# Accumulating DMAs for six of a head's eight softmax-sum additions

### What does this kernel compute?

```python
# hidden_states (4, 512, 1024), traces (4, 1601, 1024); 32 query heads, 8 key/value heads of width 32
def _lora_linear(x, W, A, B):
    return x @ W + SCALING * (x @ A @ B)
q = _lora_linear(hidden_states, Wq, Aq, Bq)     # -> (b, 32, 512, 32)
k = _lora_linear(traces, Wk, Ak, Bk)            # -> (b, 8, 1601, 32), each head used by 4 query heads
v = _lora_linear(traces, Wv, Av, Bv)
scores = jnp.einsum('bhqd,bhtd->bhqt', q, k) / jnp.sqrt(jnp.asarray(HD, q.dtype))
attn = jax.nn.softmax(scores, axis=-1)
context = jnp.einsum('bhqt,bhtd->bhqd', attn, v)
out = _lora_linear(context, Wo, Ao, Bo)
return hidden_states + out
```

### Which lines change?

The runs become (1, 2, 5, 7, 9) and (3, 4, 6, 8, 10). GpSimd adds tiles 2 and 4 itself; for tiles 5 to 10 it issues a DMA from `probs` onto `run_sum` (both in SBUF, 128 partitions x 4 KB, 512 KB) that adds as it writes. The DMAs of one run wait for each other, those of the two runs alternate. The blocks are now tile 0 at slot 10, tiles 11 and 12 at slot 13, both runs at slot 15. `summed(n, tile)` replaces the count that others wait for. `WO_PLACE` moves where two parts of Wo are put in `probs`' buffers in the last head, from tiles 4 to 7 to tiles 1 to 4. Nothing else of the kernel is touched.

```diff
--- before.py
+++ after.py
@@ -66,19 +66,32 @@
 KEY_ORDER = (NT - 1, *range(NT - 1))
 EXTRA_PAIRS = (0, 2, 10)
 assert NT + len(EXTRA_PAIRS) == PAIRS
-RUNS = ((1, 2, 3), (4, 5, 6), (7, 8, 9))
-SINGLES = (0, 10, 11, 12)
-ADDS = sum(len(r) - 1 for r in RUNS)
-ADDED_AT = {t: sum(len(x) - 1 for x in RUNS[:j]) + max(i, 1) for j, r in enumerate(RUNS) for i, t in enumerate(r)}
+RUNS = ((1, 2, 5, 7, 9), (3, 4, 6, 8, 10))
+SINGLES = (0, 11, 12)
+BY_DMA = (5, 6, 7, 8, 9, 10)
+ADD_ORDER = ((0, 2), (1, 4), (0, 5), (1, 6), (0, 7), (1, 8), (0, 9), (1, 10))
+ADDS = sum(t not in BY_DMA for _, t in ADD_ORDER)
+MOVES = [sum(t in BY_DMA for t in r) for r in RUNS]
+SUMMED = {t for r in RUNS for t in r}
+
+
+def added_up_to(tile):
+
+    run = next(j for j, r in enumerate(RUNS) if tile in r)
+    tile = max(tile, RUNS[run][1])
+    if tile in BY_DMA:
+        return "moved", run, 16 * (1 + sum(t in BY_DMA for r, t in ADD_ORDER[:ADD_ORDER.index((run, tile))] if r == run))
+    return "added", run, 1 + sum(t not in BY_DMA for _, t in ADD_ORDER[:ADD_ORDER.index((run, tile))])
+
 
 CONTEXTS = {4: (0, 1, 2), 6: (3, 4), 8: (5, 6), 10: (7, 8), 12: (9, 10), NT: (11, 12)}
-BLOCKS = {9: ((None, 0), (0, None)), 12: ((1, None),), NT: ((None, 10), (None, 11), (None, 12)), NT + 2: ((2, None),)}
+BLOCKS = {10: ((None, 0),), NT: ((None, 11), (None, 12)), NT + 2: ((0, None), (1, None))}
 BLOCK_ORDER = [block for at in sorted(BLOCKS) for block in BLOCKS[at]]
 RUN_BLOCK = {run: i for i, (run, _) in enumerate(BLOCK_ORDER) if run is not None}
 SINGLE_BLOCK = {tile: i for i, (_, tile) in enumerate(BLOCK_ORDER) if tile is not None}
 NB = len(BLOCK_ORDER)
 assert [t for at in sorted(CONTEXTS) for t in CONTEXTS[at]] == list(range(NT))
-assert sorted([*ADDED_AT, *SINGLES]) == list(range(NT)) and sorted(SINGLE_BLOCK) == sorted(SINGLES)
+assert sorted([*SUMMED, *SINGLES]) == list(range(NT)) and sorted(SINGLE_BLOCK) == sorted(SINGLES)
 assert sorted(RUN_BLOCK) == list(range(len(RUNS)))
 
 COPY_SLOT = 2
@@ -94,7 +107,7 @@
 WO_EARLY = 3
 WO_AT = {3: (6, 8), 4: (6, 10), 5: (6, 12), 6: (7, 12), 7: (7, 12)}
 UN = QT * (H // BANK)
-WO_PLACE = 4
+WO_PLACE = 1
 
 O_TILES = 5
 O_EARLY = [(k, u) for k in range(O_TILES) for u in range(UN)]
@@ -244,7 +257,7 @@
         first_ready, first_read = sem("first_ready"), sem("first_read")
         neg_ready, neg_turned, neg_stacked = sem("neg_ready"), sem("neg_turned"), sem("neg_stacked")
         second_ready, exp_done = sem("second_ready"), sem("exp_done")
-        added = sem("added")
+        added, moved = sem("added"), [sem(f"moved{j}") for j in range(len(RUNS))]
         denom_done, recip_done = sem("denom_done"), sem("recip_done")
         context_done, context_copied = sem("context_done"), sem("context_copied")
         attn_done, attn_hi, attn_lo = sem("attn_done"), sem("attn_hi"), sem("attn_lo")
@@ -272,6 +285,13 @@
         def exps(n, t):
 
             return n * TILES + (t + 1) * HALVES
+
+        def summed(n, tile):
+
+            how, run, count = added_up_to(tile)
+            if how == "moved":
+                return moved[run], n * MOVES[run] * 16 + count
+            return added, n * ADDS + count
 
         def out_tile(t, u):
             qt, nn = divmod(u, H // BANK)
@@ -418,22 +438,24 @@
             for i in range(V_FIRST, NT - 1):
                 add_values(i)
 
-            def add_run(n, j):
+            def add_tile(n, j, tile):
                 run = RUNS[j]
-                if n >= 1:
+                i = run.index(tile)
+                if i == 1 and n >= 1:
                     pool.wait_ge(denom_done, (n - 1) * NB + RUN_BLOCK[j] + 1)
-                for i in range(1, len(run)):
-                    count = n * ADDS + ADDED_AT[run[i]]
-                    pool.wait_ge(exp_done, exps(n, run[i]))
-                    if i > 1:
-                        pool.wait_ge(added, count - 1)
+                pool.wait_ge(exp_done, exps(n, tile))
+                if i > 1:
+                    pool.wait_ge(*summed(n, run[i - 1]))
+                if tile in BY_DMA:
+                    nc.gpsimd.dma_start(run_sum[:, j, :], probs[:, tile, :], accum_op=ALU.add).then_inc(moved[j], 16)
+                else:
                     nc.gpsimd.tensor_tensor(run_sum[:, j, :], probs[:, run[0], :] if i == 1 else run_sum[:, j, :],
-                                            probs[:, run[i], :], ALU.add).then_inc(added, 1)
+                                            probs[:, tile, :], ALU.add).then_inc(added, 1)
 
             for n in range(NKV):
-                for j in range(len(RUNS)):
-                    add_run(n, j)
-                    if (n, j) == (0, 0):
+                for i, (j, tile) in enumerate(ADD_ORDER):
+                    add_tile(n, j, tile)
+                    if (n, i) == (0, 1):
                         add_values(NT - 1)
 
         @block.scalar
@@ -513,7 +535,8 @@
                 if j >= 6:
 
                     act.wait_ge(context_done, WO_AT[j][0] * NT + WO_PLACE + 4)
-                    act.wait_ge(added, WO_AT[j][0] * ADDS + ADDED_AT[WO_PLACE + 3])
+                    for tile in range(WO_PLACE, WO_PLACE + 4):
+                        act.wait_ge(*summed(WO_AT[j][0], tile))
                 nc.scalar.activation(wo_parts[j][:, 0, :], wo_raw_of(j), ACT.Copy).then_inc(wo_hi, 1)
 
             for k in range(KT):
@@ -551,8 +574,8 @@
                 if n >= 1:
 
                     act.wait_ge(context_done, (n - 1) * NT + t + 1)
-                    if t in ADDED_AT:
-                        act.wait_ge(added, (n - 1) * ADDS + ADDED_AT[t])
+                    if t in SUMMED:
+                        act.wait_ge(*summed(n - 1, t))
                     else:
                         act.wait_ge(denom_done, (n - 1) * NB + SINGLE_BLOCK[t] + 1)
                 for h in range(HALVES):
@@ -941,7 +964,7 @@
                     pe.wait_ge(exp_done, exps(n, tile))
                     source, rows = probs[:, tile], rows_of(KEY_ORDER[tile])
                 else:
-                    pe.wait_ge(added, n * ADDS + ADDED_AT[RUNS[run][-1]])
+                    pe.wait_ge(*summed(n, RUNS[run][-1]))
                     source, rows = run_sum[:, run], P
                 for h in range(GH):
                     last = nc.tensor.matmul(denom_ps[h * HD:(h + 1) * HD, :], ones[0:rows, :],
```

### Where does the old version spend its time?

One profiled execution on the slowest core, in us unless ns is written; L12 is line 12 of the kernel. 1 busy time (PEld: TensorE's weight loads), 2 busy tenths in 40 slices (PEclk: granted clock), 3 DMA queues, 4 the chain that ended last, 5 costly groups with the idle time before them and its releaser, 6 DMA issues.

```text
span 337.8 us, 6268 instructions; the slowest of 8 cores (334.3 to 337.8 us)
## 1 busy us (share of the span) xinstructions
PE 321.5 (95%) x2532; PEld 230.8 (68%) x2532; DVE 218.0 (65%) x287; ACT 191.8 (57%) x368; POOL 138.4 (41%) x76
## 2 busy tenths in 40 slices
PE   2979989999979999999999999999999999999996
PEld 2979878999969986565556555555565566566664
DVE  1479891406939997658868868868778775421143
ACT  4385672418721147747857847766766658856510
POOL 2000421011500116917908809729539449358300
PEclk9999999999999999999999999999999999999999
DMA  6997969997091000040050040040160000410033
GB/s 158 283 314 216 245 160 260 246 261 209 12 237 35 0 2 0 2 120 3 0 122 4 0 122 0 21 104 0 49 197 2 2 0 3 136 52 0 2 127 124
DMA packets 18029, 32.32 MB, mean 96 GB/s; under 512 B 2256, under 2 KB 11984, under 8 KB 18000
## 3 DMA queue, kind: packets, MB, share of 16 engines
q1 hardware_dynamic: 18000, 31.92, 35.4%
HBM read 23.82 MB, written 3.15 MB: 80 GB/s over the span
## 4 chain that ended last, share of the span: by engine, by line
PE 81%; DMA 9%; DVE 3%; ACT 2%; POOL 2%; SPq 1%; issue 1%; POOLq 0%
PE bank L919 17%; PE first L906 16%; PE bank L933 16%; PE bank L947 8%; PE first L968 7%; DMA wq_raw<-in_wq 5%; PE bank L828 4%; PE bank L818 4%; PE first L828 3%; PE bank L830 2%; DMA k_stack<-keys 2%; POOL chunk L406 2%; DMA ctx_raw<-in_ctxT 2%; PE first L818 2%; PE first L830 1%; DVE chunk L611 1%
## 5 line engine op out<-in xcount | busy, mean ns | idle before, releaser
L680 DVE TENSOR_REDUCE part_max<-first 128x1 f32<-128x804 f32 x128 | 123.4, 986 | 38.8 <-PE first L906 37.5
L561 ACT ACTIVATE probs<-bank 128x512 f32<-128x512 f32 (+1 forms) x208 | 111.1, 599 | 60.1 <-PE bank L919 58.0
L430 POOL TENSOR_TENSOR run_sum<-probs 128x1024 f32<-128x1024 f32 x24 | 58.2, 2426 | 71.3 <-ACT probs L561 71.2
L919 PE MATMUL bank<-q_stack,k_stack 128*128 128x512 f32 (+1 forms) x208 | 79.7, 421 | 0.0
L906 PE MATMUL first<-k_stack,q_stack 96*128 96x402 f32 x256 | 71.1, 359 | 2.6 <-DMA k_stack<-keys 2.4
L430 POOL TENSOR_TENSOR run_sum<-run_sum,probs 128x1024 f32<-128x1024 f32 x24 | 58.0, 2418 | 3.4
L906 PEld LDWEIGHTS first<-k_stack,q_stack 96*128 96x128 f32 x256 | 44.5, 189 | 19.8 <-issue 7.6
L933 PE MATMUL bank<-probs,values 128*32 128x256 f32 (+1 forms) x832 | 57.3, 386 | 0.0
L919 PEld LDWEIGHTS bank<-q_stack,k_stack 128*128 128x128 f32 (+1 forms) x208 | 35.2, 185 | 23.7 <-issue 14.8
L933 PEld LDWEIGHTS bank<-probs,values 128*32 128x32 f32 (+1 forms) x832 | 21.0, 109 | 26.5 <-ACT probs L561 10.4
L788 PE MATMUL first<-x_parts,chunk 128*128 128x256 f32 x192 | 27.6, 304 | 8.4 <-ACT chunk L450 6.1
(11 more groups left out here) (82 smaller groups left out, 327.8 us busy)
## 6 DMA issues: line engine op xcount, KB each, us to landing
k_stack<-keys SPq DMA_DIRECT2D x24, 201.0 KB, 3.7
wq_raw<-in_wq SPq DMA_DIRECT2D x7, 512.0 KB, 9.1
ctx_raw<-in_ctxT SPq DMA_DIRECT2D x16, 192.0 KB, 7.8
q_stack<-q_scr SPq DMA_DIRECT2D x24, 128.0 KB, 2.8
wo_raw<-in_wo SPq DMA_DIRECT2D x5, 512.0 KB, 3.8
wq_raw<-in_wkv SPq DMA_DIRECT2D x8, 256.0 KB, 5.6
ctx_raw<-in_ctxT SPq DMA_DIRECT2D x16, 128.0 KB, 5.4
q_scr<-queries SPq DMA_DIRECT2D x4, 512.0 KB, 8.1
```

The source lines that it names most:

```text
L430: nc.gpsimd.tensor_tensor(run_sum[:, j, :], probs[:, run[0], :] if i == 1 else run_sum[:, j, :], probs[:, run[i], :], ALU.add).then_inc(ad ...
L561: nc.scalar.activation(probs[0:rows, t, h * BANK:(h + 1) * BANK], second[j % NSB][0:rows, :], ACT.Exp, scale=SCALE).then_inc(exp_done, 1)
L680: nc.vector.tensor_reduce(part_max[:, u, half:half + 1], first[:, 2 * half:2 * half + 2, 0:CH], AX.XY, ALU.max).then_inc(first_read, 1)
L919: nc.tensor.matmul(second[j % NSB][0:rows_of(kt), :], k_stack[n % NS][:, kt * P:kt * P + rows_of(kt)], q_stack[n % NS][:, h * BANK:(h + 1) ...
```

### What were the times without the change?

| | before |
|---|---|
| time, median of 3 runs | 340.06 us (339.53 to 340.54) |
| profiled execution | 339.57 us |
| its span, slowest core | 337.8 us (cores 334.3 to 337.8) |
| PE busy | 321.5 us, 95% |
| DVE busy | 218.0 us, 65% |
| ACT busy | 191.8 us, 57% |
| POOL busy | 138.4 us, 41% |
| DMA | 32.32 MB, mean 96 GB/s |

### What did the forecast say?

The prediction took TensorE, gapless at full clock in the eight heads, as the bound. The time before less 7.7 us for the removed products, with no wait added for the DMAs, gave 332.8 us, range 331 to 346.

### Faster or slower?

New time over old: 1.1491, so slower.

The kernel after the change takes 391.16 us (median of 4 runs, 390.31 to 392.37) against 340.30 us before (339.53 to 340.68): ratio 1.1491, 95% interval 1.1449 to 1.1533. The profiled execution took 391.06 us.

The account below looks back on a forecast made before the run.

Parts of the forecast that it names:

- The gain: TensorE in the eight heads: two products with ones fewer per head save 6.9 to 9.1 us, taken as 7.7.
- The limit: Chain of tiles 6, 8 and 10 in each head: about 16 us of room, some 5.4 us per DMA, issue included.
- The length of one DMA alone: Accumulating DMA of 512 KB onto the run sum: 4 to 5.5 us expected, 5.5 being 3.8 plus 1.7.
- The step that failed: Chains of three DMAs per head: at 4 to 5.5 us per DMA the sums are ready, or nearly, when read.
- the other DMA traffic: DMA queues in a head: called small, 25 us x 0.17.
- strongest way to a slower kernel: Each head's end: DMA 7 us, chain 21 instead of 16, TensorE waits 4.5 us, about 368 us; slower overall had 0.32.

### Why was the prediction wrong?

**The main cause.** The change made the kernel 51 us slower because its accumulating DMAs land too late. TensorE stops in all eight heads until the two run sums are there, and in seven of them its clock is at 1.2 GHz for some microseconds afterwards. With the same DMAs as plain copies, in the same schedule, the kernel took 333.4 us instead of 391.16 (its sums are then incomplete); with all additions back on GpSimd and the new order of blocks kept, 337.26 us. In the profiled executions the copying kernel and the changed one differ by 57.7 us of span (331.6 and 389.3). Waits for run sums are 40.6 us of it, and 18.2 us are the longer busy time of the same 2404 matmuls (315.9 and 334.1 us); these two give 58.8. Against them stand the 6.2 us of span that the plain copies kept below the kernel before (337.8 to 331.6).

**The gain: real, but below its range.** The prediction put the two products with ones that leave each head at 6.9 to 9.1 us and took 7.7. With the DMAs made harmless 6.2 us of span came through, 6.8 us by the times (340.24 to 333.4, one execution).

**The limit: right.** It said that two chains of three DMAs decide, and that one DMA may take 5.4 us at most. With only one chain of three DMAs a head and no other additions beside it, they landed in 4.8 us in the median. In the three heads in which the last one took 4.5 to 6.3 us TensorE did not stop; in the five in which it took 7.4 to 7.9 it stopped for 1.5 to 2.4 us, and the kernel took 348.05 us.

**The length of one DMA alone: right.** It expected 4 to 5.5 us: 3.8 us for a plain transfer, read off a load from HBM, and up to 1.7 us because the destination has to be read as well. A lone one lands in 4.5 to 4.9 us, a plain copy of the same 512 KB in 3.1, so both terms were somewhat large. The time that it holds all 16 engines doubles, from 1.35 to 2.87 us. Whether the reading or the adding takes the extra time no run separates. The Trainium skill, "DMA: Bandwidth & Descriptors", section "Anatomy of one DMA — SWDGE (gpsimd) path", gives 2.0 us + bytes / 436e3 us for a DMA issued by GpSimd; an estimate by it is 3.2 us for 512 KB. The trace of the plain copies agrees (3.1 us); the accumulating ones are slower than that.

**The step that failed: one DMA's time was used for two chains beside the loads.** The prediction priced each link of a chain at the 4 to 5.5 us of a DMA by itself. It called the other DMA traffic small, by the mean of 17% over a head, and did not count that the two chains run at once. The 16 engines are shared: six times 2.87 us is 17 us of them per head, and the loads come in a burst just when the last DMA of each chain runs. So in the head that ends at 252.9 us the three DMAs of the later chain took 6.23, 5.59 and 9.69 us where 5.4 was the limit, and the chain 22.6 us where there was room for 16. That the loads are a part of it: released three slots later they brought the kernel from 391.16 to 364.73 us, and in the one head of the changed kernel that has no loads beside its chains TensorE waited 1.7 us in all, where the others with loads of queries and keys have 5.4 to 7.3. That the second chain is a part of it: a chain by itself lands in 4.8 us in the median instead of 6.2, and without the other chain's DMAs the kernel took 348.05 us (that run leaves three additions per head out). Each of the two alone costs a stop of 1.5 to 2.4 us in these heads; together they cost about three times that.

**What was left out: the clock.** The prediction's strongest way to a slower kernel had a DMA of 7 us, a stop of 4.5 us per head and 368 us. This mechanism came true: the three DMAs just named take 7.2 us in the mean, and the waits are 40.6 us over eight heads, 5.1 each. But the 18 us of slower matmuls were in neither branch; with the longer waits they make up the distance from 368 to 391 us. After the stop at 214 us the clock was 0.50 from 219 to 225 us while TensorE was working nearly all the time.

**The range and the chances.** The prediction was 332.8 us, in a range of 331 to 346, and it gave faster a chance of 0.63. The range assumed that a late sum costs only what it is late by. A chain estimated at up to 5.5 us per DMA against a limit of 5.4 had no slack, and a miss can recur in all eight heads.

### What carries over to other kernels?

When work moves from an engine to DMAs, count the time in which they hold the DMA engines, all of them that are in flight at once with the loads of that very stretch, and not the landing of one alone: here an accumulating DMA within SBUF held the 16 engines twice as long as a plain one. A chain whose links wait for each other has to meet its reader with slack in the worst slot, and a missed reader on TensorE costs the wait and, in most heads here, slower matmuls after it. The cheap first trial is to keep the new schedule and leave the additions where they were: that alone gave 0.9913 of the time before.

### What was not expected of the hardware?

A product of VectorE with both inputs in SBUF (`attn`, 128x256 in f32) takes 0.42 us by itself, but a median of 2.1 us in the kernel before, 2.0 with all additions on GpSimd and 2.8 with one chain on GpSimd, where GpSimd's additions of 2.4 to 2.7 us run at the same time. With the one chain this was followed by five stops of TensorE, 8.3 us in all and 1.7 at most, and much of the 364 us comes from there: with these three additions left out altogether it was 348. The Trainium skill, "SBUF — State Buffer", section "Who interferes with whom", says that a VectorE instruction with two inputs in SBUF contends with a GpSimd instruction that reads SBUF; these traces agree. It is also the likely reason, argued and not tried by itself, why all additions on GpSimd gave 337.26 us and the plain copies 333.4: TensorE's waits for VectorE, 4.1 us in the first, are absent in the second.

A short stop was enough for the clock. In the kernel with one chain of DMAs and GpSimd's additions beside it, the granted clock was 0.62 over the 9 us after 1.67 us of idle time. In the kernel with the one chain alone it was 0.57 over 8 us after a stop of 1.55 us, and 1.00 after stops of 1.50 and 1.82 us. So the length of the stop alone does not decide it; what does stays open.

Issuing an accumulating DMA kept GpSimd 0.86 us, a plain one 0.53 us.
